# A fused graph and feed-forward kernel: the last quantiser's multiplication by its block scales moves from VectorE to GpSimd

**Trace summary.** How to read it: one execution, slowest core, us unless ns; L and a number is a source line. 1 busy time by engine, 2 the same in 40 slices (tenths; PEclk the granted TensorE clock), 3 DMA queues, 4 the chain that set the end, 5 groups by cost and what they waited for, 6 DMA issues and landing times. The chain is left out here.

```text
span 1954.4 us, 24178 instructions
## 1 busy us (share of the span) xinstructions
PE 1454.1 (74%) x6464; PEld 830.9 (43%) x6465; DVE 1110.3 (57%) x2595; ACT 445.9 (23%) x1359; POOL 865.0 (44%) x981
## 2 busy tenths in 40 slices
PE   0021110888999849999999486799999999869998
PEld 0011110333355524444444265566666666535554
DVE  8955350777333301112111286788989889659895
ACT  0010100110000000000000121467666666601010
POOL 0678776000211026666661142777777777200000
PEclk9999999999999869999999798899999999789999
DMA  8021111000200076656640321221122224020001
GB/s 331 16 65 28 25 28 14 1 1 1 109 1 1 0 296 209 236 197 218 232 157 22 97 78 45 59 61 57 54 56 56 58 55 54 12 110 11 22 33 41
DMA packets 66428, 153.66 MB, mean 79 GB/s; under 512 B 20793, under 2 KB 32048, under 8 KB 66230
## 3 DMA queue, kind: packets, MB, share of 16 engines
q0 software_dynamic: 28160, 58.99, 12.2%
q1 hardware_dynamic: 21414, 62.74, 8.9%
q10 hardware_dynamic: 16784, 31.07, 4.5%
HBM read 117.24 MB, written 35.16 MB: 78 GB/s over the span
## 5 line engine op out<-in xcount | busy, mean ns | idle before, releaser
L642 POOL DMA_INDIRECT chunk_rows<-chunk_row,chunk_address x160 | 211.3, 1320 | 104.1 <-issue 104.1
L903 PE MATMUL hidden_ps<-ixing_and_expert_weights,token_turned 128*128 x544 | 238.2, 596 | 0.2
L1226 POOL DMA_INDIRECT left_of_edge<-left_rows,gather_index x200 | 192.9, 965 | 86.7 <-issue 47.2
L862 POOL DMA_INDIRECT edge_rows<-edge_row,source_i x160 | 189.4, 1184 | 48.8 <-issue 48.8
L1329 ACT ACTIVATE edge_value<-left_of_edge,edge_value 128x64 f32<-128x64 f32 x800 | 195.8, 336 | 0.1
L274 PE MATMUL mix_product<-chunk_source,chunk_member 128*128 128x256 f32 x376 | 130.4, 434 | 79.0 <-DVE chunk_source L260 70.2
L977 DVE TENSOR_TENSOR expert_hidden<-hidden_ps,expert_bias 128x512 f32<-128x512 f32 x17 | 11.8, 691 | 259.1 <-PE hidden_ps L903 259.1
L903 PEld LDWEIGHTS hidden_ps<-ixing_and_expert_weights,token_turned 128*128 128x128 f32 x544 | 102.7, 191 | 123.9 <-issue 123.9
L724 PE MATMUL node_product<-mix,ixing_and_expert_weights 128*128 128x512 f32 x320 | 140.4, 598 | 1.9 <-PEq L97 1.9
L1261 DVE TENSOR_REDUCE slot_best<-score_spread_ps 128x4 f32<-128x512 f32 x200 | 136.8, 685 | 5.9 <-PE score_spread_ps L1386 5.7
L1401 PE MATMUL message_ps<-left_of_edge,ident 128*128 128x256 f32 x400 | 125.0, 396 | 0.0
(11 more groups left out here) (319 smaller groups left out, 2468.0 us busy)
## 6 DMA issues: line engine op xcount, KB each, us to landing
ixing_and_expert_weights<-in_L_ffn_w SPq DMA_DIRECT2D x8, 4096.0 KB, 16.2
expert_weight<-in_L_ffn_w POOLq DMA_DIRECT2D x8, 2048.0 KB, 8.9
token_rows<-zeros ACTq DMA_DIRECT2D x17, 512.0 KB, 15.9
slot_token<-token_rows ACTq DMA_DIRECT2D x17, 512.0 KB, 3.7
expert_rows<-expert_result ACTq DMA_DIRECT2D x17, 512.0 KB, 2.8
x_nodes<-in_x SPq DMA_DIRECT2D x9, 512.0 KB
out<-x_nodes SPq DMA_DIRECT2D x9, 512.0 KB
expert_bias<-in_L_ffn_b SPq DMA_DIRECT2D x8, 512.0 KB, 18.2
```

What stands on the lines that cost most here:

```text
L642: pool.indirect_dma_start(out=chunk_rows, out_offset=bass.IndirectOffsetOnAxis(ap=chunk_address[:, j:j + 1], axis=0), in_=chunk_row[:, j, ...
L862: pool.indirect_dma_start(out=edge_rows, in_=c.edge_row[:, j, :], in_offset=None, out_offset=bass.IndirectOffsetOnAxis(ap=c.edge_address[: ...
L903: ins = pe.matmul(hidden_ps[:, j, cols], token_turned[:, j, k, :], weight1[:, buffer, k, cols], start=(k == 0), stop=(k == KT - 1))
L1226: pool.indirect_dma_start(out=left[:, j, k, :], out_offset=None, in_=left_rows, in_offset=bass.IndirectOffsetOnAxis(ap=index[:, j, k:k + 1 ...
```

**Old kernel.**

| what | value |
|---|---|
| time, median of 3 runs | 1954.28 us (1953.42 to 1955.34) |
| the profiled execution's own time; its span | 1956.16 us; 1954.4 us |
| the last stage in the trace, from the load of its first weight | about 1715 us to the end |
| busy from 1829.20 to 1849.10 us (19.90 us): TensorE, VectorE, GpSimd | 19.83, 18.37, 1.13 us |
| waits of TensorE for VectorE's addition of results, from 1736 to 1950 us | 5.8 us in 3 waits |
| TensorE's transposes of the mean of tiles 3 and 4 begin at | 1759.16 and 1775.01 us |
| chain that ended last, last tile: the final multiplication, then an addition of a result, then three transposes | 1.23, 0.61, 0.56 us |

**Computes.**

```python
def fp4_quant_dequant(x):                      # BLOCK = 16
    xb = x.reshape(shape[:-1] + (shape[-1] // BLOCK, BLOCK))
    scale = jnp.maximum(jnp.max(jnp.abs(xb), axis=-1, keepdims=True) / 6.0, 1e-12)
    idx = jnp.searchsorted(_MID, jnp.abs(xb / scale))
    return (_GRID[idx] * jnp.sign(xb) * scale).reshape(shape)

gate = fp4_linear(x, w_gate)                   # both operands quantised
y = fp4_linear(x, w_up)
return fp4_linear(jax.nn.silu(gate) * y, w_down)

x = x + gnn_1(layernorm(x))                    # ends with out @ W_up
x = x + ffn_1(layernorm(x))
```

**Patch.** The node quantiser's tenth and last operation, the multiplication of the rounded ratios (128x1024) by the block scales, is no longer issued on VectorE. A new function issues it on GpSimd, as a third step of GpSimd's pipeline, for tile g+2, behind that tile's inverse deviation. It waits for the ninth step of the quantiser on VectorE and raises the same semaphore as before. The hidden values' quantiser and the weights' quantisers are unchanged.

```diff
@@ -359,7 +359,7 @@
                                          self.inverse[:, j, 0:1], ALU.subtract, ALU.mult).then_inc(ready, 1)
             if quantised is not None:
                 dve.wait_ge(self.plain_ready, t + 1)
-                quantised.vector(dve, t, self.normal[:, j, :], self.normal[:, j, :])
+                quantised.vector(dve, t, self.normal[:, j, :], self.normal[:, j, :], finished_elsewhere=True)
 
     def gpsimd(self, pool, t, j):
 
@@ -1459,7 +1459,14 @@
         self.step = sem(name + "_step")
         self.done = sem(name + "_done")
 
-    def vector(self, dve, n, source, target, rows=P):
+    def finish(self, pool, n, target):
+
+        blocks = lambda ap: ap.rearrange("p (b q) -> p b q", q=QB)
+        pool.wait_ge(self.step, n * self.VECTOR + self.VECTOR)
+        self.nc.gpsimd.tensor_tensor(blocks(target), blocks(self.ratio[:]), spread(self.scale[:], 2, QB), ALU.mult
+                                     ).then_inc(self.done, 1)
+
+    def vector(self, dve, n, source, target, rows=P, finished_elsewhere=False):
 
         v = self.nc.vector
         blocks = lambda ap: ap.rearrange("p (b q) -> p b q", q=QB)
@@ -1478,7 +1485,8 @@
         link(v.tensor_scalar(rounder, rounder, 1.0, self.ROUNDER, ALU.max, ALU.mult))
         link(v.tensor_tensor(ratio, ratio, rounder, ALU.add))
         link(v.tensor_tensor(ratio, ratio, rounder, ALU.subtract))
-        v.tensor_tensor(blocks(target), blocks(ratio), spread(scale, 2, QB), ALU.mult).then_inc(self.done, 1)
+        if not finished_elsewhere:
+            v.tensor_tensor(blocks(target), blocks(ratio), spread(scale, 2, QB), ALU.mult).then_inc(self.done, 1)
 
 
 def output_and_feed_forward(nc, c, w_up, total, in_rows, down_rows, out):
@@ -1539,7 +1547,8 @@
                 nc.gpsimd.tensor_tensor(mean[:, j:j + 1, :, :], total[:, bass.ds(t, 1), :, 0:HW],
                                         spread(inverse[:, bass.ds(t, 1), :], 3, HW), ALU.mult).then_inc(means, 1)
 
-            pipeline(pool, NT, [(3, make_mean), (2, lambda t, j, r: norm.gpsimd(pool, t, j))])
+            pipeline(pool, NT, [(3, make_mean), (2, lambda t, j, r: norm.gpsimd(pool, t, j)),
+                                (2, lambda t, j, r: first.finish(pool, t, norm.normal[:, j, :]))])
 
         @block.vector
         def _(dve):
```

**Effect.** Slower: a run takes 0.72% more time than it did.

The kernel took 1969.51 us (median of 4 runs, 1966.61 to 1969.92) against 1954.81 us (median of 4 runs) for the kernel before: 14.7 us or 0.75% slower by the medians; the ratio estimated from all these runs is 1.0072, with a 95% interval of 1.0055 to 1.0089. The forecast was 1969 us.

A forecast was written before the change was run, and what follows sets the result against it. TensorE was taken to set the pace, VectorE nearly as full, with GpSimd's order of work deciding; 10.5 + 3 + 4.6 - 3.3, about +15 us, gave 1969 us, within 1962 to 1976.

The forecast's parts named there:

- four terms: Over the last stage: 10.5 us, 3 us and 4.6 us lost, 3.3 us given back, about +15 us.
- GpSimd's order decides: On GpSimd in the fill, tile 2's mean stands behind the new multiplication, which waits for the quantiser, and starts 11 us later.
- The multiplication's price: On GpSimd, the moved multiplication takes 2.35 us, like an equally large one there, instead of 1.23 on VectorE.
- The fill, +10.5 us until tile 3's transposes: In the fill, tile 0's turning comes 8.4 us later and tile 3's mean about 2 us late: +10.5 us in all.
- The first round without projection: The first round, without projection, grows from 15.9 us to 20.5: +4.6 us in the sum.
- The steady rounds, +3 us against 3.3 us of waits given back: Five steady rounds lose 0.4 to 0.8 us each; about 3 us of TensorE's waits for VectorE go.
- The ring: In steady rounds, addition to quantiser's end 12.4 us, then 3.2, then 4.9 for transposes and product: 20.5, or about 20.9.
- Nothing for the last tile: At the last tile, no change: a multiplication of 2.35 us instead of 1.23 beside 0.61 + 0.56 us of other work.
- The forecast's rival: GpSimd is early enough and TensorE's 5.8 us of waits for VectorE vanish, giving 1949 us; faster was given 0.04.

**Why the prediction was right.**

The main cause of the 14.7 us is an order on GpSimd, not the price of the moved multiplication. GpSimd makes the attention mean of the tile after next, which TensorE transposes and multiplies ahead of the quantised tiles that follow; in the pipeline's fill TensorE has nothing else to do meanwhile. The change put the multiplication, which waits for the whole quantiser on VectorE, in front of that mean. With the mean put ahead again, and the multiplication still on GpSimd, the kernel took 1951.26 us, 18.3 us less than with the change and 4.3 us less than the kernel before (1955.58 us in the same series of runs); with the multiplication on VectorE and only a wait on GpSimd in its place, it took 1965.70 us, 10.1 us more than the kernel before. One mean of ten, that of tile 2 in the fill, accounts for most: put ahead alone it brought the changed kernel from 1969.51 to 1958.39 us.

The forecast added up four terms, and its mechanism holds in all four; part of its close agreement in time is luck, as the items below show. Times of a stretch are from one traced execution of each kernel.

- **GpSimd's order decides: right.** The forecast said that the mean of tile 2 would start 11 us later. Counted from tile 0's inverse deviation it went from 0.56 to 10.92 us, 10.4 us later. The Trainium skill (PSUM — Partial Sum Buffer, section Engine vs sequencer instructions) states that GpSimd's queue is strict FIFO, first in, first out; the trace agrees: behind a 1.93 us multiplication at 1848.33 us the mean, whose inputs had long been there, starts at 1850.22.
- **The multiplication's price, set at 2.35 us: 0.42 too high.** It took 1.93 us. The price came from GpSimd's other multiplication of 128x1024 elements; the moved one reads a scale 16 times over. No run here separates what makes the difference. The Trainium skill (GPSIMD Engine Reference, section 3.1 Elementwise — side-by-side cycle accounting) gives about 2.6 cycles per element for two inputs, which at the 1.2 GHz of its first page, Trainium Kernel Development and Optimization (section NeuronCore Architecture), makes an estimate of 2.2 us; the measured 1.93 decides here.
- **The fill, +10.5 us until tile 3's transposes: right in kind, 1.7 us too much.** From tile 0's inverse deviation it went from 23.70 to 32.48 us, +8.8. The turning of tile 0 (TensorE's transposes of the quantised tile) moved by 7.0 us (from 10.56 to 17.60 us behind that inverse deviation) where 8.4 was forecast, and TensorE then waited 3.32 us for tile 3's mean where about 2 was forecast. What the sum missed lay between: tile 0's product with the first input weight had taken 6.66 us, behind a wait of 3.05 us for VectorE that is gone after the change, and now took 4.97.
- **The first round without projection (from tile 3's transposes to tile 4's), +4.6 us: too little.** It went from 15.85 to 22.31 us, +6.5. TensorE had idled 3.32 us ahead of tile 3's transposes, and the product behind them took 6.52 us, at a granted clock of 0.56, where it took 3.70 at 1.00 before; a slower product after a wait was not in the sum.
- **The steady rounds, +3 us against 3.3 us of waits given back: right in sign, 0.6 us off.** The forecast let the held mean close a ring of 20.5 to 20.9 us a round. The five rounds together went from 104.46 to 103.54 us. The first went from 20.02 to 21.63 us and the last three from 20.0 or 20.1 to between 20.3 and 20.6; the one between, in which TensorE had waited 2.86 us for VectorE's addition, fell from 24.23 to 20.67. The ring was right to some tenths. That VectorE is busy for 18.4 us of the round from 1819.26 to 1839.36 us was misread: it is 17.48 us there, and 18.37 in the stretch from 1829.20 to 1849.10; no term of the sum hangs on it.
- **Nothing for the last tile: wrong by 1.9 us.** From tile 9's transposes to the end it went from 70.55 to 68.61 us. The forecast hid the longer multiplication beside the additions of a result; all but 0.68 us of it, for which TensorE waited, was hidden. But TensorE's wait for VectorE just ahead fell from 2.71 to 1.60 us, and the matmuls behind were faster: the transposes of the last tile took 1.09 us instead of 1.91 and the twelve projection matmuls 5.32 instead of 6.17.
- **Not in the forecast at all: +2.8 us ahead of the first changed instruction.** The first two products of the stage took longer in the profiled execution after (23.02 against 20.23 us up to tile 0's inverse deviation). So part of the close agreement, 1969 us forecast and 1969.51 measured, is luck: where the change acts lie 8.78 + 6.46 - 0.92 - 1.94 = 12.38 us of the traced 15.17, against 14.8 in the forecast's sum. How much of the 2.8 us the medians hold is not known, since each kernel was traced once.
- **The forecast's rival, that GpSimd is early enough and the time falls to 1949 us: not this kernel, but near.** With the mean ahead of the multiplication the time was 1951.26 us, so most of the gain named there is real (2.4 of the 5.8 us of waits for VectorE's additions stayed), and the order alone took it away here.

**What to carry to other kernels.**

An operation moved to a mostly idle engine brings its waits with it: what stands behind it in that engine's program now waits for its inputs too. Look up what the engine does next, who needs that and when, and put the early-needed work ahead; here that turned a loss of some 14 us into a gain of 4.3. In a software pipeline look at the fill apart from the steady rounds: one mean of ten was worth 11 us. In the fill TensorE had no other work to hide the mean's delay and idled 14.7 us for it; in the last four steady rounds it idled at most 0.5 us for a mean.

**What the runs showed of the hardware.**

A wait of TensorE cost more than its length. These are the stretches between the transposes of tiles 4, 5, 6 and 7 in the kernel before, and then the middle one in a kernel that has the multiplication on GpSimd behind the mean; columns: stretch, its us, busy us and instructions of PE, PEld, DVE, ACT and POOL, the granted clock, DMA share and GB/s:

```profile
1775.01:1795.03 20.02, 19.75 (x66) 11.21 (x65) 18.44 (x29) 2.29 (x7) 1.16 (x2) 1.00 0.00 1
1795.03:1819.26 24.23, 21.37 (x66) 11.75 (x65) 22.03 (x34) 2.40 (x7) 1.13 (x2) 0.93 0.05 22
1819.26:1839.36 20.10, 19.75 (x67) 11.21 (x66) 17.48 (x29) 2.29 (x7) 1.16 (x2) 1.00 0.07 27
...
```

```profile
1794.67:1814.95 20.28, 19.68 (x66) 11.18 (x65) 18.61 (x32) 2.39 (x7) 4.37 (x4) 1.00 0.06 26
...
```

In the middle round of the kernel before TensorE waited 2.86 us for VectorE. The granted clock of that round was 0.93, so that part of it ran at the lower of TensorE's two levels (1.2 instead of 2.4 GHz): the product behind the wait took 5.30 us at 0.68, and 3.70 in the rounds beside it. The round took 4.2 us more than its neighbour. With the multiplication off VectorE that wait shrank to 0.60 us, and the round kept 1.00 and took 20.28 us. The clock also differed at the start of the stage, before the change can act, in the stretch from the end of the first transposes to VectorE's addition of the second product, before and then after:

```profile
1720.74:1732.40 11.66, 9.24 (x18) 3.68 (x18) 1.22 (x1) 0.74 (x2) 0.00 (x0) 0.86 0.75 309
...
```

```profile
1715.93:1730.47 14.54, 12.10 (x19) 4.67 (x18) 1.22 (x1) 0.74 (x2) 0.00 (x0) 0.69 0.60 248
...
```

Here the same work took 11.66 us at a clock of 0.86 and 14.54 us at 0.69. In both kernels TensorE had idled some 7 us for the first weight before; two of the five traces have the short form and three the long one. They differ already ahead of that idling: TensorE's last eight matmuls before it took 3.8 us in the two short traces (granted clock 0.50 in the kernel before), and in two of the long ones 2.02 us (1.00 in the kernel after). In the third long trace they took 3.60 us, so this does not settle it, and what decides between the two forms stays open.

VectorE's normalisation slows when GpSimd makes the mean beside it. Its ten executions before, where the mean ran at the same time in eight of them, and after, where it never did:

```profile
L358 DVE TENSOR_SCALAR last_normal<-x_nodes,last_moments,last_inverse_deviation x10: 812/1093/1253, 1736.1 to 1908.0; 128x1024 f32<-128x1024 f32 x6, 128x1024 f32 x4
...
```

```profile
L358 DVE TENSOR_SCALAR last_normal<-x_nodes,last_moments,last_inverse_deviation x10: 811/812/815, 1734.1 to 1920.3; 128x1024 f32<-128x1024 f32 x6, 128x1024 f32 x4
...
```

It took 0.81 us alone and mostly 1.09 us (1.00 to 1.25) beside the 0.61 us mean, so the change gave VectorE some 0.28 us beyond the multiplication in each of eight tiles. Where the mean stood ahead of the moved multiplication again, the same eight took 1.00 to 1.10 us; where only tile 2's mean did, one took 1.10 us and nine 0.81. The Trainium skill (SBUF — State Buffer, section Who interferes with whom) lists `tensor_scalar` among the operations that can contend with GpSimd for a shared pair of ports; the trace agrees that it slows, but in most of the eight by 0.28 us, less than half of the mean's length, while the page says that the loser blocks fully. VectorE's addition of results, which ran beside the new multiplication in seven of ten tiles, kept its time: 679 ns median before, 686 ns after.
